# A return step one pair later, 97 blocks in place of 100 a half, and no filler matmuls, in a kernel with 16 sorted experts

### What is the reference?

```python
x = x + conv(_ln_c(x))          # channel norm, 64->16 channels, 2-D FFT, gain by angle and radius,
                                # inverse FFT, 16->64 channels; conv(v) returns v + enhanced
t = tokens(x)                   # 8192 tokens of 64
t = t + ffn(_ln_t(t))           # 16 experts, hidden 128, top 2 of a softmax, weights made to sum to 1
# ffn: logits = t @ gate_w + gate_b; top_probs, top_idx = top_k(softmax(logits), 2)
# hidden = silu(t @ w1[e]) * (t @ w2[e]); y = hidden @ w3[e]; out = sum of the two experts by weight
```

### What does the change do?

`BACK_LAG` goes from 1 to 2 and `RESULT_LAG` from 2 to 3, so `back_to_tokens(m-2)` stands where `back_to_tokens(m-1)` stood and `result(n)` comes one pair later in ScalarE's program. `SLOT_BLOCKS` becomes 97, with 25 quads as before: the last quad of a half (q = 24 and 49) has one block in place of four, and all its matmuls, copies, loads and stores are cut to it. Its octet is loaded as 25 groups and turned in strips of 25 columns put 26 apart. The fillers go. Lines move by some 15 (975 becomes 990, 993 becomes 1008).

```diff
-SLOT_BLOCKS = -(-((HT * TGROUPS + E * (GBLK - 1)) // GBLK) // QUAD) * QUAD
-NQ = SLOT_BLOCKS // QUAD
+SLOT_BLOCKS = (HT * TGROUPS + E * (GBLK - 1)) // GBLK
+NQ = -(-SLOT_BLOCKS // QUAD)
-FILLERS, HALF1_FILLED = 1, 6
-RET_START, RET_STEPS, BACK_LAG = 4, 18, 1
-RESULT_LAG = 2
+RET_START, RET_STEPS, BACK_LAG = 4, 18, 2
+RESULT_LAG = 3
...
+        def blocks_in(q):
+
+            return min(QUAD, SLOT_BLOCKS - QUAD * (q % NQ))
...
+        def quad_groups(o):
+
+            return min(QG, blocks_of(o) * GBLK)
...
             def store_y(q):
                 k, i = q // NQ, q % NQ
                 sp.wait_ge(y_done, q + 1)
-                sp.dma_start(sorted_y[k][i * QW:(i + 1) * QW, :].rearrange("(b p) c -> p b c", p=BW),
-                             ys[q % YS_RING][0:BW, :].rearrange("p (b c) -> p b c", b=QUAD)).then_inc(y_stored[q % YS_RING], 16)
+                sp.dma_start(sorted_y[k][i * QW:i * QW + blocks_in(q) * BW, :].rearrange("(b p) c -> p b c", p=BW),
+                             ys[q % YS_RING][0:BW, 0:blocks_in(q) * C].rearrange("p (b c) -> p b c", c=C)).then_inc(y_stored[q % YS_RING], 16)
...
-                    if a == 0 and q < NQ + HALF1_FILLED:
-                        stay_warm(FILLERS, bank[first_bank + q % 2])
-                    for b in range(QUAD):
+                    for b in range(blocks_in(q)):
                         dst = bank[first_bank + q % 2][:, b * BW:(b + 1) * BW]
...
-                for b in range(QUAD):
+                for b in range(blocks_in(q)):
                     last = nc.tensor.matmul(y_bank(q)[0:BW, b * C:(b + 1) * C], hid[:, q % RING, b * BW:(b + 1) * BW],
...
-                for b in range(QUAD):
+                for b in range(blocks_in(q)):
                     last = nc.vector.tensor_copy(fetched_w[:, (q % FETCH_RING) * QUAD + b, 0:parts_read * HID],
```

More of the change, by code:

```diff
@@ L273, in build @@
         block_end = sb("block_end", [E, HALVES])
-        past = sb("past", [E, HALVES, SLOT_BLOCKS], F16)
+        past = sb("past", [E, HALVES, NQ * QUAD], F16)
         owner = sb("owner", [1, HALVES, OCTETS * OCT], I32)
@@ L358, in blocks_of, with quads_in @@
             return min(OCT, SLOT_BLOCKS - OCT * o)
+        def blocks_in(q):
+            return min(QUAD, SLOT_BLOCKS - QUAD * (q % NQ))
+        def quads_in(o):
+            return -(-blocks_of(o) // QUAD)
+        def quad_groups(o):
+            return min(QG, blocks_of(o) * GBLK)
         def quads_through(n):
@@ L430, in load @@
                 k, o = n // OCTETS, n % OCTETS
-                w = blocks_of(o) // QUAD
+                w, groups_in = quads_in(o), quad_groups(o)
                 if o == 0:
@@ L449, in _ @@
                 k, o = n // OCTETS, n % OCTETS
-                for h in range(blocks_of(o) // QUAD):
+                for h in range(quads_in(o)):
                     store_y(NQ * k + 2 * o + h)
@@ L609, in tokens_out @@
             def tokens_out(n):
-                w = blocks_of(n % OCTETS) // QUAD
+                w, groups_in = quads_in(n % OCTETS), quad_groups(n % OCTETS)
                 act.wait_ge(xt_ps, n + 1)
@@ L613, in tokens_out @@
                     act.wait_ge(h2_done, quads_through(n - 2))
-                turned = bank[XT_BANK].bitcast(F16)[:, 0:w * QW].rearrange("p (h s b g) -> p h b g s", s=GRP, b=QUAD, g=GBLK)
-                kept_at = xt[:, n % 2, 0:w * QW].rearrange("p (h b g s) -> p h b g s", s=GRP, b=QUAD, g=GBLK)
+                apart = groups_in + groups_in % 2
+                turned = bank[XT_BANK].bitcast(F16)[:, 0:w * GRP * apart].rearrange("p (h s n) -> p h s n", h=w, s=GRP)
+                turned = turned[:, :, :, 0:groups_in].rearrange("p h s (b g) -> p h b g s", g=GBLK)
+                kept_at = xt[:, n % 2, 0:w * groups_in * GRP].rearrange("p (h b g s) -> p h b g s", h=w, s=GRP, g=GBLK)
                 for h in range(w):
@@ L623, in gate @@
                     act.wait_ge(hid_done, q - 1)
-                nc.scalar.activation(gated[:, q % 2, 0:QW], bank[q % 2][:, 0:QW], ACT.Silu, scale=1.0 / WSCALE).then_inc(silu_done, 1)
+                w = blocks_in(q) * BW
+                nc.scalar.activation(gated[:, q % 2, 0:w], bank[q % 2][:, 0:w], ACT.Silu, scale=1.0 / WSCALE).then_inc(silu_done, 1)
             def y_out(q):
@@ L629, in y_out @@
                     act.wait_ge(y_stored[q % YS_RING], 16 * (q // YS_RING))
-                nc.scalar.activation(ys[q % YS_RING][0:BW, :], y_bank(q)[0:BW, 0:QUAD * C], ACT.Copy, scale=1.0 / (WSCALE * HSCALE * WT_SCALE)).then_inc(y_done, 1)
+                w = blocks_in(q) * C
+                nc.scalar.activation(ys[q % YS_RING][0:BW, 0:w], y_bank(q)[0:BW, 0:w], ACT.Copy, scale=1.0 / (WSCALE * HSCALE * WT_SCALE)).then_inc(y_done, 1)
             def high_part(m):
@@ L855, in owners_for @@
                 pe.wait_ge(past_done, k + 1)
-                nc.tensor.matmul(bank[MISC_BANK][0:HT, 2 * P:2 * P + SLOT_BLOCKS], ones[0:E, 0:HT], past[:, k, :], start=True, stop=True).then_inc(owner_ps, 1)
+                nc.tensor.matmul(bank[MISC_BANK][0:HT, 2 * P:2 * P + SLOT_BLOCKS], ones[0:E, 0:HT], past[:, k, 0:SLOT_BLOCKS], start=True, stop=True).then_inc(owner_ps, 1)
             def sort_pair(n, a):
@@ L925, in transpose_tokens @@
                     pe.wait_ge(xt_done, n)
-                for r in range(blocks_of(o) // QUAD * GRP):
-                    last = nc.tensor.transpose(bank[XT_BANK].bitcast(F16)[:, r * QG:(r + 1) * QG], xg[:, n % XG_RING, r * P:(r + 1) * P], ident16[0:QG, 0:QG])
+                w = quad_groups(o)
+                apart = w + w % 2
+                for r in range(quads_in(o) * GRP):
+                    last = nc.tensor.transpose(bank[XT_BANK].bitcast(F16)[:, r * apart:r * apart + w], xg[0:w, n % XG_RING, r * P:(r + 1) * P], ident16[0:w, 0:w])
                 last.then_inc(xt_ps, 1)
```

11 lines of the change are left out of this document (6 added, 5 removed).

### Where does the old version spend its time?

The page is one execution under the profiler, slowest core; times in us unless marked ns, Lnnn a source line. Parts: engine busy times, 40 slices in busy tenths (PEclk is TensorE's granted clock), DMA queues, the critical chain, the costliest instruction groups (busy, mean ns, idle before and its releaser), DMA issues. The chain is left out here.

```text
span 373.5 us, 8436 instructions
## 1 busy us (share of the span) xinstructions
PE 277.1 (74%) x2886; PEld 229.5 (61%) x2886; DVE 244.9 (66%) x664; ACT 212.4 (57%) x486; POOL 99.6 (27%) x96
## 2 busy tenths in 40 slices
PE   3969666967372862699999988886778777790985
PEld 3837345855152532588888877775667667780764
DVE  1973674498899979498977766445554555521895
ACT  3868844662073753487878764454554555540674
POOL 2016264340044532222223240051112210003770
PEclk9958985555855588599999999998999998895799
DMA  8996333330011113214344434362333432122551
GB/s 228 343 251 227 122 119 121 123 123 7 0 55 70 51 62 104 91 50 126 114 125 115 118 107 106 93 178 78 93 89 88 129 101 59 40 64 71 153 176 61
DMA packets 44254, 41.39 MB, mean 111 GB/s; under 512 B 27564, under 2 KB 39070, under 8 KB 43574
## 3 DMA queue, kind: packets, MB, share of 16 engines
q1 hardware_dynamic: 40886, 30.35, 27.8%
q0 software_dynamic: 3168, 10.50, 8.7%
q10 hardware_dynamic: 160, 0.01, 0.0%
HBM read 20.71 MB, written 20.14 MB: 109 GB/s over the span
## 5 line engine op out<-in xcount | busy, mean ns | idle before, releaser
L1326 DVE SCALAR_TENSOR_TENSOR power<-banks,fold 128x500 f32<-128x500 f32 x50 | 33.8, 677 | 62.9 <-ACT fold L624 57.0
L1413 POOL DMA_INDIRECT sorted_x<-xs,addr x32 | 34.6, 1081 | 100.4 <-ACT xs L591 98.9
L1419 POOL DMA_INDIRECT xs<-sorted_y,back x32 | 32.3, 1010 | 107.4 <-DMA sorted_y<-filt 57.6
L975 PE MATMUL banks<-w_all,power 128*125 x400 | 55.4, 284 | 0.5
L975 PEld LDWEIGHTS banks<-w_all,power 128*125 128x125 f32 x400 | 49.5, 195 | 4.2 <-issue 2.3
L591 ACT CAST xs<-banks 128x384 f16<-128x384 f32 x64 | 27.1, 439 | 37.5 <-PE banks L871 37.5
L1317 DVE COPY work<-w_all 128x512 uint16 (+1 forms) x200 | 40.0, 263 | 8.8 <-issue 8.7
L624 ACT ACTIVATE fold<-banks 128x500 f32<-128x500 f32 x50 | 29.9, 597 | 19.9 <-PE banks L963 19.3
L963 PE MATMUL banks<-shared,work 128*128 128x125 f16 x300 | 40.9, 223 | 0.0
L962 PE MATMUL banks<-shared,work 128*128 128x125 f16 x300 | 40.9, 225 | 0.0
L638 ACT CAST xs<-xs 64x320 f16<-64x320 f32 x64 | 29.2, 456 | 20.4 <-DVE xs L1330 14.8
(11 more groups left out here) (192 smaller groups left out, 578.4 us busy)
## 6 DMA issues: line engine op xcount, KB each, us to landing
sorted_x<-zeros SPq DMA_DIRECT2D x2, 3125.0 KB
w_raw<-sorted_x SPq DMA_DIRECT2D x24, 250.0 KB
sorted_y<-filt SPq DMA_DIRECT2D x26, 125.0 KB
sorted_y<-enh SPq DMA_DIRECT2D x24, 125.0 KB
w_raw<-in_L_ffn_w SPq DMA_DIRECT2D x5, 512.0 KB, 16.0
xs<-in_x SPq DMA_DIRECT2D x8, 256.0 KB, 5.2
out<-cen_sq SPq DMA_DIRECT2D x8, 256.0 KB, 2.7
shared<-in_t_fwd SPq DMA_DIRECT2D x1, 1024.0 KB, 7.8
```

The costliest lines, as they stand in the source:

```text
L975: last = nc.tensor.matmul(y_bank(q)[0:BW, b * C:(b + 1) * C], hid[:, q % RING, b * BW:(b + 1) * BW], of_expert(experts[(q % NQ % 2) * QUAD ...
L1326: nc.vector.scalar_tensor_tensor(hid[:, q % RING, 0:QW], bank[2 + q % 2][:, 0:QW], HSCALE / WSCALE, gated[:, q % 2, 0:QW], ALU.mult, ALU.m ...
L1413: nc.gpsimd.indirect_dma_start(out=sorted_x[k].rearrange("(g s) c -> g (s c)", s=GRP), out_offset=bass.IndirectOffsetOnAxis(ap=addr[:, k, ...
L1419: nc.gpsimd.indirect_dma_start(out=yl[m % YL_RING].rearrange("g s c -> g (s c)"), out_offset=None, in_=sorted_y[k].rearrange("(g s) c -> g ...
```

### How fast was the old version?

| | us |
|---|---|
| three runs, median | 378.09 |
| three runs, lowest and highest | 378.05, 382.96 |
| the profiled execution's own time | 375.32 |
| its span, first to last instruction | 373.5 |

### What happened to the run time?

Change in run time: -6.0%.

The changed kernel takes 355.91 us in the median (354.04 to 357.74, 4 runs) against 379.61 for the kernel before (378.05 to 382.96, 4 runs beside it). The ratio is 0.940, with a 95% interval of 0.936 to 0.945: 6% faster. The profiled execution took 354.04 us with a span of 352.1, against 375.32 and 373.5.

What follows compares the result with a forecast made beforehand. A ring of waits through VectorE's low part was taken to bound quads 30 to 46. Gains of 15.5 + 4.1 + 2.9 = 22.5 us took 375.3 to 352.8; plus 2.8 for the median, 356 us, range 348 to 366.

Steps and rivals of the forecast that it cites:

- The ring through the low part: Quads 30 to 46: gate, product, fetch, weigh, low part, return, up, all in a row; 4.91 us where VectorE reads registers.
- The return one pair later: Loop's return uses the low part of the quad before: 4.64 to about 3.6 us a quad, 15.5 us gained.
- the ring: ScalarE's and VectorE's next ring: high part waits for weigh, ahead of the next gate; 3.25 us, mean 3.56 a quad.
- TensorE's own stream: TensorE's work per loop quad: return, up and down matmuls, records, mean, owners' read and turning; 3.54 us in the mean.
- my high end: Most the later return could give in the loop: 16.5 us of wait plus clock, called 20 us.
- Rival A: Loop's ring only loosened, ScalarE's order becomes the row of waits: 4.2 us a quad, time 365, chance 0.20.
- Fillers: Removing 31 fillers on TensorE: 21 in the full stretch by 0.15 us, ten by 0.1, sum 4.1 us.
- My sign for it: Quads 0 to 20 take 62 us instead of 65; if still 65, the fillers cost nothing.
- Rival C: TensorE's clock falls without fillers: 1.6 us a quad, 406 us if all 31 quads, deciding from 14; chance 0.04.
- 97 blocks: Shorter quads 24 and 49: 1.2 us at quad 24, 1.7 at the end, together 2.9 us.
- The store's term: At the end, the last store with 125 pieces instead of 500 was taken to give 0.5 us.
- The tail: From 341 us, spaced by VectorE: starts when the experts end and keeps its length, no gain from the lag.

Runs made afterwards that it cites:

- the lags alone: The kernel before with BACK_LAG 2 and RESULT_LAG 3, all 100 blocks and 31 fillers kept: 356.49 us, ratio 0.939; a second time 357.56 us, ratio 0.944.
- weigh first: The changed kernel with weigh(m) ahead of fetch(q+2) in VectorE's program: 353.74 us, ratio 0.930.
- the fillers put back: The changed kernel with the 31 fillers put back in quads 0 to 30: 356.77 us, ratio 0.942.

### Why was the prediction right, and where it was not?

The forecast of 356 us and the measured 355.9 agree closer than their parts do, and that is luck: one term was too small and two too large, and the gain of 23.7 us in place of 22.5 met a median of the kernel before that was 379.6 and no longer the 378.1 of the sum.

- *What bounds the kernel.* Right. The ring through the low part was the bound of the loop; the lag alone takes it away (79.0 to 60.0 us in quads 30 to 47).
- *The return one pair later: 15.5 us.* The mechanism was right, the size too small. The gates' 3.28 and 3.68 are the sums of the ring (3.25, and 0.31 to 0.4 for registers), so the 0.07 us a quad that I allowed for two engines in each other's way were nothing. TensorE's own stream was summed at 3.54 in the mean and is less: with weigh first quads 32 to 38 take 3.35 each. I had called 16.5, the idle time ahead of the one-hot matmuls, nearly a cap. Measured are 19.0 with the lags alone: 16.1 of waits gone (13.1 + 3.4 against 0.4), and some 3 that are left over, which I put down to the clock, 0.93 to 1.00; that stood only at my high end, and no run measures it by itself. A further 1.7 us went in quads 47 to 49, which the sum did not have; that TensorE comes to them further ahead is my reading, not tested. In all 20.7 by the gates, and 23.2 and 22.0 by the medians of the lags alone and of the kernel before beside them.
- *Rival A*, a row of waits of 4.2 us a quad, did not happen: ScalarE's tokens_out lies between two gates with 0.8 us to spare.
- *Fillers: 4.1 us.* This step failed. On TensorE alone each is worth 0.22, in the stretch with sorts at full clock 0.13 (the 2.7 us forecast as 3.1), and then, in about half of the profiles, the same amount comes back at quads 4 and 5, through a read of owners of 2.6 us and a fall of the clock behind it. The sum had neither. Alone: 0.6 us in the median, ratio 0.993 to 1.001. My sign for it, quads 0 to 20 at 62 us in place of 65, was misread from the windows: by the gates they took 61.2 before and 58.5 in the changed kernel's first profile, 61.8 in its second.
- *Rival C*, TensorE's clock. It happened in pieces, not as a whole. Up to quad 47 the falls last from 3.4 us to the 17.1 of the changed kernel's first profile (224.5 to 241.6). With one of 3.4 us in it the loop took 1.0 to 1.3 us more (61.5 to 61.8 against 60.5), with one of 10.2 us 2.7 to 3.2 (63.2 and 63.7), and quads 20 to 30 with that of 17.1 us 4.3 more (32.9 against 28.6). The waits ahead of the falls are in these differences. I had it at 0.04 as one large event and put nothing into the sum for the small ones, which is one reason why the fillers were sized too high. By my own test (PEclk under 0.9 between 160 and 250 us) it shows in the changed kernel, 0.70 from 214 to 240. What I had taken from the trace for it, 1.00 from 222 to 249 with fillers, was one execution: with fillers that window had 1.00 in four profiles, and 0.88 and 0.87 in two (the latter with fillers only from quad 20). Without them it had 0.70 to 0.96 in eight. The Trainium skill, "TensorE: Matmul & The Clock Gate", "Part 1: The HAM clock gate", has activity release the throttle; the traces agree as a tendency. But the filler of each quad did not hold the clock up: with it in place there was a fall within a wait of 1.15 us of the filler itself.
- *97 blocks: 2.9 us.* Measured by the gates 2.2, and less in the medians (see the fillers put back): 1.0 in quads 20 to 30 (forecast 1.2), and 1.2 at the end, 0.2 in quads 47 to 49 and 1.0 from quad 49's gate to the gather (forecast 1.2 for the work and 0.5 for the store). The store's term had the wrong sign. From quad 49's gate to the end of the last output copy it is 1.46 us in place of 2.98, but from there to the first gather 5.94 in place of 5.42 (5.8 to 5.9 in three more profiles with 97 blocks, 5.4 in both of the lags alone). The chain that ended last shows why:

```profile
314.15 0.23 ACT filt L645
314.38 0.83 SPq L454
315.20 0.04 issue
315.25 4.33 DMA sorted_y<-filt
```

  The transfer with 125 pieces lasts 4.33 us against 4.66, but it begins 0.87 us after the copy's end in place of 0.02: quad 49's work is now so short that SyncE is still issuing quad 48's store.
- *The tail* kept its length, 31.8 us from the first gather against 32.1. From the last output copy to the end it is 37.7 us, where I had 37.5 less up to 1.

So 22.5 us were forecast as 15.5 + 4.1 + 2.9; by the runs the 23.7 between the medians of 379.6 and 355.9 are some 21 to 23 for the lags, and 1 to 3 for blocks and fillers together, of which the gates give the blocks the larger part.

What stays open: what decides in which execution the clock falls at quad 4, 25 or 40. Up to quad 47 each fall follows a wait of TensorE of 0.7 to 2.4 us or begins in it, and the same wait is followed by a fall in one execution and not in another. That one filler a quad lessens the falls is likely from fourteen profiles, and not proved.

### What carries over to other kernels?

Where no engine is full, write out the ring of waits and look for the one instruction whose consumer could take last round's result: moving TensorE one pair behind VectorE needed no buffer more and was worth nearly all of the 6%. Then sum the next ring and the fullest engine, since those, not the idle time removed, say where it stops. And do not count the removal of cheap filler work at its price: measure it alone, over several profiles, because what it saves can come back in waits and in the clock elsewhere.

### What did the runs show that I had not expected?

- GpSimd's memset went by elements, not bytes: three of 128 x 1280 float16 take 3.66 us, of 128 x 640 float32 (the same bytes) 1.77. VectorE's copies beside them are held up with them, 3.13 against 1.64, and 0.90 where the memsets are cut to 4 columns.
- The read of eight owners into registers takes 0.6 to 1.3 us in most quads, and 2.2 to 2.6 in one quad of seven of the nine profiles without fillers in quads 0 to 19, on TensorE and VectorE at the same time. What makes it long is open.
- The same program has a falling clock in other places from one execution to the next: 0.70 from 214 to 240 us in one profile, 0.93 there and 0.64 from 276 to 286 in another. The medians of both sets are within 1.2 us (355.91, 354.75).
- The last store, of 125 rows in place of 500, is 0.33 us shorter by itself, and yet the gather begins 0.5 us later behind the last copy, since a full store is issued just ahead of it. What brings the gather 1.0 us forward is the shorter work before that copy.
